# First loads in another order and layout, with seven bf16 products on TensorE ahead of them, in a top-k graph layer on one Trainium2 core

### What does this kernel compute?

```python
# x: (8192, 128), adj: (8192, 8192), W_proj and W_gcn: (128, 128), T = 350
sim = jnp.tanh(adj * adj)
filt = sim * (adj > 0)
vals, idx = jax.lax.top_k(filt, T)          # per row; rows hold about 30 nonzeros,
nnz = jnp.sum(filt != 0, axis=1)            # so top_k drops none of them here
keep = jnp.arange(T)[None, :] < nnz[:, None]
new_adj = jnp.zeros_like(filt).at[rows, idx].set(jnp.where(keep, vals, 0.0))
h2 = jnp.tanh(x @ W_proj + b_proj)
feat = jax.nn.relu(new_adj @ (h2 @ W_gcn) + b_gcn)
return _layernorm(x + feat)
```

### What was edited?

The first loads are issued in another order: SyncE's queue no longer carries group 0 of `xT`, which becomes the first load of ScalarE's queue, and groups 1, 2, 3 of `xT` come one place earlier among the chunks of tiles 0 and 1. The number and the size of the loads ahead of tile 2 in SyncE's queue stay the same. `xT` is stored in HBM group by group, each group one contiguous 256 KB block (before: 128 rows of 2 KB with a stride of 32 KB). The three loads of epilogue weights move from ahead of ScalarE's first work to behind its tanh of tile 1, and TensorE's wait for them moves from ahead of the first block to its end. TensorE begins with seven bf16 products of ones, 128x128 by 128x512, into a PSUM bank that the real counts later overwrite; `ones` grows from 128 to 512 columns for them. TensorE's program order of all other work is unchanged.

```diff
+WARM_UP = 7
...
-        ones = sb("ones", [P, P], BF16)
+        ones = sb("ones", [P, BANK], BF16)
...
             def load_xT(q):
-                sp.dma_start(hid[:, q, :], xT[:, q * TC * P:(q + 1) * TC * P]).then_inc(xT_loaded[q], 16)
-
-            def load_chunks(t):
-                for c in range(TC):
-                    sp.dma_start(ring[:, t, c, :], adj_tiles[0, t, :, c, :]).then_inc(
-                        chunk_loaded[t * TC + c], 16)
+                sp.dma_start(hid[:, q, :], xT_tiles[q]).then_inc(xT_loaded[q], 16)
+
+            def load_chunk(t, c):
+                sp.dma_start(ring[:, t, c, :], adj_tiles[0, t, :, c, :]).then_inc(chunk_loaded[t * TC + c], 16)
...
             sp.dma_start(wp_sb[:, :], w_proj).then_inc(wp_loaded, 16)
-            load_xT(0)
-            load_chunks(0)
             load_xT(1)
+            load_chunk(0, 0)
+            load_chunk(0, 1)
             load_xT(2)
-            load_chunks(1)
+            load_chunk(0, 2)
+            load_chunk(0, 3)
+            load_xT(3)
+            for c in range(TC):
+                load_chunk(1, c)
             for t in range(2, NT):
-                for q in (2 * t - 1, 2 * t):
+                for q in (2 * t, 2 * t + 1):
                     if q < NT:
                         load_xT(q)
                 load_tile(0, t, t >= R)
...
                         if t == 0:
                             for q in HIDDEN_FIRST[1:]:
                                 hidden(q)
+                        else:
+                            for dst, src in ((wg_sb[:, :], w_gcn), (bias_g[:, :], b_gcn.partition_broadcast(P)),
+                                             (ident[:, :], identity)):
+                                act.dma_start(dst, src).then_inc(epilogue_weights_loaded, 16)
...
+            act.dma_start(hid[:, 0, :], xT_tiles[0]).then_inc(xT_loaded[0], 16)
             act.dma_start(bias_p[:, :], b_proj.partition_broadcast(P)).then_inc(bias_p_loaded, 16)
-            for dst, src in ((wg_sb[:, :], w_gcn), (bias_g[:, :], b_gcn.partition_broadcast(P)),
-                             (ident[:, :], identity)):
-                act.dma_start(dst, src).then_inc(epilogue_weights_loaded, 16)
...
                 if first:
+                    pe.wait_ge(epilogue_weights_loaded, 16 * 3)
 
                     pe.wait_ge(hidden_biased, NT)
 
+
+            pe.wait_ge(constants_set, 1)
+            for _ in range(WARM_UP):
+                nc.tensor.matmul(counts[:, :], ones[:, 0:P], ones[:, :], start=True, stop=True)
             pe.wait_ge(wp_loaded, 16)
             for q in HIDDEN_FIRST:
                 hidden(q)
-            pe.wait_ge(constants_set, 1)
-            pe.wait_ge(epilogue_weights_loaded, 16 * 3)
...
-        "xT": np.ascontiguousarray(x.T),
+        "xT_tiles": np.ascontiguousarray(x.T.reshape(D, n // (TC * P), TC * P).transpose(1, 0, 2)),
```

More of the change, by code:

```diff
@@ L35, in top_k_graph_layer @@
     x: bass.AP,
-    xT: bass.AP,
+    xT_tiles: bass.AP,
     w_proj: bass.AP,
@@ L702, in _ @@
             pe.wait_ge(flag_step, 2)
-            nc.tensor.matmul(counts[:, ROWT:ROWT + 1], ones[:, :], above[:, :], start=True,
+            nc.tensor.matmul(counts[:, ROWT:ROWT + 1], ones[:, 0:P], above[:, :], start=True,
                              stop=True).then_inc(rows_above, 1)
```

### What does the profiler show before the change?

One profiled execution on the slowest core, in us unless ns is written; L12 is line 12 of the kernel. 1 busy time (PEld: TensorE's weight loads), 2 busy tenths in 40 slices (PEclk: granted clock), 3 DMA queues, 4 the chain that ended last, 5 costly groups with the idle time before them and its releaser, 6 DMA issues.

```text
span 939.2 us, 6127 instructions
## 1 busy us (share of the span) xinstructions
PE 914.3 (97%) x2369; PEld 422.6 (45%) x2369; DVE 842.6 (90%) x443; ACT 811.3 (86%) x311; POOL 186.8 (20%) x86
## 2 busy tenths in 40 slices
PE   5999999999999999999999999999999999999994
PEld 3554444444444444444444444444444444444442
DVE  4799999999999999989998999989999899998943
ACT  4899979989898998979899798988989799897940
POOL 0000000082002900046000740009100190004601
PEclk9999999999999999999999999999999999999997
DMA  8999988879887898878988799887988789887300
GB/s 331 418 424 429 363 315 306 313 274 336 329 289 288 315 330 322 297 275 326 336 306 314 269 325 344 288 318 285 328 323 301 273 313 343 310 317 269 112 22 24
DMA packets 39008, 281.77 MB, mean 300 GB/s; under 512 B 2753, under 2 KB 19777, under 8 KB 22849
## 3 DMA queue, kind: packets, MB, share of 16 engines
q1 hardware_dynamic: 30064, 276.90, 79.3%
q10 hardware_dynamic: 8912, 4.46, 1.6%
HBM read 277.15 MB, written 4.19 MB: 300 GB/s over the span
## 4 chain that ended last, share of the span: by engine, by line
PE 97%; DMA 1%; POOL 0%; DVE 0%; SPq 0%; issue 0%; DVEq 0%
PE accT L628 93%; PE turned L657 1%; DMA hid<-xT 1%; PE accT L610 1%; PE turned L610 1%; PE accT L640 1%; SPq L238 0%; POOL rstd L210 0%; PE counts L650 0%; DVE norm_sb L533 0%; PE turned L666 0%; DVE bn L523 0%; DVE y_sb L515 0%; DVE y_sb L519 0%; POOL var_eps L208 0%
## 5 line engine op out<-in xcount | busy, mean ns | idle before, releaser
L628 PE MATMUL accT<-ring,hid 128*128 128x512 f32 x2032 | 877.5, 593 | 0.0
L628 PEld LDWEIGHTS accT<-ring,hid 128*128 128x128 f32 x2032 | 384.9, 190 | 476.3 <-issue 475.8
L327 ACT ACTIVATE ring<-ring 128x4096 f32<-128x4096 f32 x126 | 452.1, 3615 | 3.4 <-DVE ring L410 0.7
L324 ACT ACTIVATE ring<-ring 128x4096 f32<-128x4096 f32 x88 | 317.8, 3611 | 79.2 <-DVE ring L422 76.0
L439 DVE SCALAR_TENSOR_TENSOR pair_mark<-ring 128x4096 bf16<-128x4096 f32 x56 | 247.6, 4421 | 39.1 <-issue 29.1
L422 DVE TENSOR_SCALAR ring<-ring 128x4096 f32<-128x4096 f32 x88 | 198.6, 2284 | 7.4 <-DMA ring<-adj_tiles 7.4
L410 DVE SCALAR_TENSOR_TENSOR ring<-ring 128x4096 f32<-128x4096 f32 (+1 forms) x46 | 176.8, 3863 | 0.1
L224 POOL TENSOR_TENSOR neg_mean<-moments,pool_const 128x8 f32<-128x8 f32 x7 | 15.1, 2154 | 699.3 <-DVE moments L477 699.3
L444 DVE TENSOR_TENSOR marks<-marks,pair_mark 128x4096 bf16<-128x4096 bf16 x56 | 128.3, 2292 | 1.9
L210 POOL TENSOR_TENSOR rstd<-var_eps,pool_const 128x8 f32<-128x8 f32 (+1 forms) x9 | 41.9, 4660 | 0.7
L439 DVE SCALAR_TENSOR_TENSOR marks<-ring 128x4096 bf16<-128x4096 f32 x8 | 35.3, 4417 | 0.0
(11 more groups left out here) (38 smaller groups left out, 163.9 us busy)
## 6 DMA issues: line engine op xcount, KB each, us to landing
ring<-adj_tiles SPq DMA_DIRECT2D x126, 2048.0 KB, 7.8
hid<-xT SPq DMA_DIRECT2D x16, 256.0 KB, 19.0
ring<-adj_tiles SPq DMA_DIRECT2D x8, 512.0 KB, 9.2
x_sb<-x SPq DMA_DIRECT2D x8, 512.0 KB, 9.0
out<-norm_sb ACTq DMA_DIRECT2D x7, 512.0 KB, 8.9
out<-norm_sb ACTq DMA_DIRECT2D x2, 256.0 KB, 2.3
wp_sb<-w_proj SPq DMA_DIRECT2D x1, 64.0 KB, 2.9
bias_p<-b_proj ACTq DMA_DIRECT2D x1, 64.0 KB, 4.1
```

Of the source, the lines that this page charges most:

```text
L324: nc.scalar.activation(ring[:, t % R, :, :], ring[:, t % R, :, :], ACT.Square).then_inc(act_squared, 1)
L327: nc.scalar.activation(ring[:, t % R, :, :], ring[:, t % R, :, :], ACT.Tanh).then_inc(filtered, 1)
L628: last = nc.tensor.matmul(accT[:, parity, a, :], hid[:, t, c * D:(c + 1) * D], ring[:, t % R, c, a * BANK:(a + 1) * BANK], start=(t == 0 a ...
```

### How fast was the old version?

| what | before |
|---|---|
| time, median of 3 runs | 940.85 us (940.75 to 941.26) |
| profiled execution: its own time, its span | 941.03 us, 939.2 us |
| granted TensorE clock, mean of the span | 0.994 |
| TensorE matmul busy | 914.3 us (97%) |
| VectorE, ScalarE busy | 842.6 us (90%), 811.3 us (86%) |
| chain that ended last | PE 97%, DMA 1% |
| DMA, 0 to 4 us | busy share 0.31, 80 GB/s |
| DMA, 4 to 8 us | busy share 0.78, 240 GB/s |
| DMA, 8 to 25 us | busy share 0.94 to 1.13, 393 to 445 GB/s |
| first `hidden` product starts, first tanh of a chunk of tile 0 starts | 5.73 us, 9.75 us |
| VectorE waits for tile 2 to land, for tile 3 to land | 3.01 us, 3.98 us |

### What did the forecast say?

The prediction took TensorE to bound the kernel, never idle from 16.75 us on. An earlier tile 2 (-0.9 us) and a returning slow stretch (+2.4 us) gave +1.5 us, weighed to +1.3: 942.2 us, range 939.0 to 943.5 us.

### What happened to the run time?

Change in run time: +0.19%.

| what | before | after |
|---|---|---|
| time, median of 20 runs | 940.81 us (940.59 to 941.30) | 942.75 us (940.85 to 944.67) |
| after over before | | 1.0019 (95% interval 1.0013 to 1.0025) |
| profiled execution: its own time, its span | 941.03 us, 939.2 us | 944.11 us, 942.3 us |
| spread of the 20 runs | 0.71 us | 3.82 us |
| TensorE matmul busy in the profiled span | 914.3 us | 919.4 us |

By the medians the kernel became 1.94 us slower (942.75 - 940.81), about 0.2%, and its runs, which had agreed within 0.7 us, now lie 3.8 us apart. The profiled execution is one of the slower ones: its span grew by 3.1 us.

A forecast was written before the change was run, and what follows sets the result against it.

The forecast's parts named there:

- TensorE bounds the kernel; the time moves only if the start of its steady run moves: Whole kernel: from 16.75 us on TensorE never idles, so only an earlier or later start changes the time.
- The lead can't be kept, because tile 2's landing, clip, square and tanh set its start: Ahead of tile 2: it lands at 25.02 us, its tanh ends at 34.63, only 0.66 us before TensorE took it.
- Tile 0 from about 10 us, tile 1 and its groups done near 28 us, so some 6 us of idle time: Early tiles: tile 0 starts near 10 us instead of 16.75, tile 1 with groups 5 and 6 ends near 28, not 35.29.
- The seven products take the slow stretch off the early work: Kernel start: the warm-up products remove 2.42 us of slowness from a hidden group (1.19) and tile 0 (1.23).
- Tile 2 lands 0 to 0.5 us earlier, so it starts 0.9 us sooner: Tile 2: with loads reordered and late weights in its transfer, it starts near 34.4 us, worth -0.9 us.
- The slow stretch returns at tile 2 and costs 2.4 us: Tile 2, after some 6 us of idle TensorE: slowness like that after the early wait likely returns, +2.4 us.
- bad case: Tile 2 lands no earlier, slow stretch as long as the first, plus the second hidden group's share: 943.4 us.
- Sum +1.5 us, weighed down to +1.3: Whole kernel: -0.9 + 2.4 = +1.5 us at most likely, taken as +1.3 because only part of the slow stretch may return.
- The rival, that TensorE stays at speed over the gap: Idle time ahead of tile 2 costs no speed, leaving -0.9 us, 939.9 us; no separate chance given (faster overall 0.16).
- The lowest case: TensorE stays at speed and tile 2 lands 1 us earlier: 938.9 us; no separate chance given.

### Why the time rose by 1.9 us, about 0.2%, near what was predicted

The main cause: the change moved TensorE's wait from the start of the kernel to the place ahead of tile 2, and the half clock behind that wait costs more than the change gained. In the profiled run TensorE idled 4.42 us until tile 2's tanh was done, was then granted 0.50 of its clock (1.2 GHz) from 35.08 to 41.10 us, and tile 2 took 10.11 us against 6.87 before: -0.21 us for the earlier start, +3.24 us for tile 2, +3.03 us in all, out of 3.1 us of span. With the idle time filled by twenty small products, and the rest of the change in place, tile 2 took 7.02 us and the kernel 941.29 us against 942.75; with the seven products at the start left out as well and sixteen in the idle time it took 941.01 us, the time of before. With only the seven left out, and the idle time not filled, it stayed at 942.76 us, so they are not the cause.

The Trainium skill's page "TensorE: Matmul & The Clock Gate" describes this in its section "HAM oscillation — how this bites in real kernels": a wait for data between two groups of matmuls lets the gate throttle the clock again, and the next group starts cold. In this trace it was so: 1.00 up to the idle time, 0.50 for the 6.02 us behind it. Without the seven products, behind 3.51 us of idle time, the next tile did not start cold: the granted clock was 0.97 over 34.50 to 36.50 us and 0.50 only after that, and tile 2 took 8.80 us.

Point by point:

- "TensorE bounds the kernel; the time moves only if the start of its steady run moves": held. The 3.03 us by which tile 3 was late were 3.04 us at the last piece of the last block (916.17 and 919.21 us). TensorE has no wait in between in which they could be won back.
- "The lead can't be kept, because tile 2's landing, clip, square and tanh set its start": held. Tile 2 started at 35.08 us, 0.14 us behind its tanh, although tile 0 had started 4.0 us ahead of before (12.56 against 16.54). In six further variants of the kernel it started at 34.6 to 35.6 us, whatever they did to the first tiles.
- "Tile 0 from about 10 us, tile 1 and its groups done near 28 us, so some 6 us of idle time": direction right, size off. Tile 0 started at 12.56 us, since the load of group 2 (the third group of 512 hidden rows, which TensorE computes ahead of tile 0), with two chunks ahead of it, let TensorE wait until 10.69 us, and tile 1's groups ended at 30.66 us. The idle time was 4.42 us.
- "The seven products take the slow stretch off the early work": missed for the most part. Group 2 still took 2.08 us, at a granted 0.50, behind its wait of 3.16 us for its load, where it takes 0.89 us at full clock; tile 0 took 7.66 us in this run. In the other profiled kernels of the new order it took 7.97 to 8.75 us with the seven and 8.61 and 8.74 us without them. It cost nothing, as the early work no longer counts. With the seven products alone put into the kernel before, the time stayed too, at 940.91 us.
- "Tile 2 lands 0 to 0.5 us earlier, so it starts 0.9 us sooner": missed in the profiled run, where VectorE took it at 25.34 us against 25.02, and tile 2 started 0.21 us sooner. The 0.9 us was to come from 0.25 us of landing and from closing the 0.66 us between the tanh and the start; 0.52 us of the latter came, and the landing took 0.32 us back. No gain in landing is shown: in six profiled runs with the new order VectorE took tile 2 at 24.87 to 25.86 us, in the two with the old order at 25.02 and 24.90.
- "The slow stretch returns at tile 2 and costs 2.4 us": right in kind, mis-sized. It cost 3.24 us in the profiled run and 1.93 us in the one without the seven (8.80 - 6.87). The prediction took one cost from one stretch of before; in these two runs the loss differs by the moment at which the clock fell, before tile 2 started or 1 us into it. The prediction's bad case had 3.24 us for the slow stretch (2.42 and 0.82 for a second hidden group) and 943.4 us in all; the profiled run lost just that at tile 2, and five of the 20 runs took 944.1 to 944.7 us.
- "Sum +1.5 us, weighed down to +1.3": the median was +1.94 us. Against the profiled run's +3.03 us both terms were too kind: 0.9 instead of 0.21 us of credit for the start of tile 2, and 2.4 instead of 3.24 us for the slow stretch. The median came nearer to the sum than that run did, probably because many runs lost less in the slow stretch; no quicker run of this kernel was profiled. So the kind of cost was foreseen, but that the median fell 0.55 us from the forecast of 942.2 is partly luck: the runs spread over 3.8 us, which was not foreseen, and the weighing from 1.5 down to 1.3 us went the wrong way.
- The rival, that TensorE stays at speed over the gap (939.9 us), did not happen. Where the gap was filled, so that TensorE did stay at speed, the kernels took 941.0 to 941.3 us, not 939.9: tile 3 started only 0.35 and 0.43 us earlier, and nothing of that showed in the medians. The lowest case, 938.9 us with tile 2 landing 1 us earlier, also counted 0.25 us of landing twice: 940.85 - 0.66 - 1.0 is 939.2.

### What carries over to other kernels?

Before feeding the first tiles faster, find the first tile whose chain of load and preparation ends just as it is needed; a lead over it becomes a wait, and is worth no more than the slack there (0.66 us here). A wait that moves from the start, where TensorE is slow anyway, into the steady run can cost its clock a second time; so judge a warm-up by what TensorE does until the point that binds, and if a wait there can't be avoided, fill it, and the whole of it: with ten filling products instead of twenty, four of ten runs still took 942.2 to 943.2 us. When a change widens the spread of the runs without moving the median much, look for a stretch whose granted clock differs from run to run. The mean over the whole span may hide it: it was 0.989 or 0.990 in all 20 runs here, the quickest included.

### What did the runs show of the hardware that was not expected?

- The granted clock of the profile read 1.00 over 4 to 20 us in the kernel before, while a group of hidden rows (four f32 products of 128x128) took 2.08 us. With the seven products put in front of the kernel before, the same group took the same 2.08 us, and there the profile granted 0.5 from 7.8 us on. So, by its durations, the first slow stretch of before was most likely at half clock as well, and the column's 1.00 ahead of the first change was not a reading to build on; durations were. The Trainium skill's page "TensorE: Matmul & The Clock Gate", in the caveats of its section "Seeing it yourself", warns that such events in trn2 traces have been unreliable; the two runs agree.
- With this idle time in place (4.42 us in the profiled run), one and the same kernel lost between about 0 and 3.9 us (940.85 to 944.67 us against 940.81 before). With the idle time half filled, six runs lost nothing and four lost over 1 us; with it filled and the seven products left out, ten runs lay within 0.75 us.
- Three loads of 64 KB put back early into ScalarE's queue, with the idle time filled, cost 0.7 us by the medians (942.03 against 941.29 us), although they are 0.19 MB beside the 7.9 MB of three tiles and six groups of xT. In the profiled runs tile 2 was taken at 25.86 us against 24.96; each is one execution, and why so small a load costs so much was not tried.
